# Layer 0's front by halves of the tokens, and the sums over experts 0 to 3 by ScalarE and GpSimd

**Profile.** The page is one execution under the profiler, slowest core; times in us unless marked ns, Lnnn a source line. Parts: engine busy times, 40 slices in busy tenths (PEclk is TensorE's granted clock), DMA queues, the critical chain, the costliest instruction groups (busy, mean ns, idle before and its releaser), DMA issues.

```text
span 204.2 us, 4526 instructions; the slowest of 8 cores (201.1 to 204.2 us)
## 1 busy us (share of the span) xinstructions
PE 177.0 (87%) x1548; PEld 132.9 (65%) x1548; DVE 153.4 (75%) x395; ACT 137.5 (67%) x250; POOL 63.3 (31%) x86
## 2 busy tenths in 40 slices
PE   1097039999889999999999999999999999999971
PEld 0053012444435467987888987999999898787851
DVE  4527189999989999832699999456848728999953
ACT  4055244585368998997889995612785999896930
POOL 8366800432007966224166534110302000000000
PEclk9999755999969999999999999999999999999996
DMA  5622759999940899996035241378732320000000
GB/s 113 189 69 77 190 147 239 313 260 279 266 161 3 124 166 329 230 352 245 5 104 196 112 142 64 105 148 194 234 84 67 80 67 0 0 5 0 3 16 13
DMA packets 21590, 27.53 MB, mean 135 GB/s; under 512 B 4864, under 2 KB 12936, under 8 KB 21568
## 3 DMA queue, kind: packets, MB, share of 16 engines
q1 hardware_dynamic: 18880, 25.92, 46.7%
q10 hardware_dynamic: 2688, 1.32, 2.5%
HBM read 25.62 MB, written 1.61 MB: 133 GB/s over the span
## 4 chain that ended last, share of the span: by engine, by line
PE 75%; DVE 11%; issue 3%; POOL 3%; ACT 3%; ACTq 2%; DMA 2%; DVEq 0%; POOLq 0%
PE ps L895 20%; PE ps L878 13%; PE ps L882 7%; PE ps L817 7%; PE ps L797 5%; PE ps L750 3%; PE ps L653 3%; DVE maxq L1425 3%; PE ps L785 2%; PE ps L647 2%; PE ps L757 2%; PE ps L740 2%; DMA front<-in_front 2%; ACTq L547 1%; PE ps L764 1%
## 5 line engine op out<-in xcount | busy, mean ns | idle before, releaser
L895 PE MATMUL ps<-w2s,mid 128*128 128x128 f32 x384 | 51.2, 278 | 0.1
L895 PEld LDWEIGHTS ps<-w2s,mid 128*128 128x128 f32 x384 | 47.2, 192 | 3.4 <-issue 2.0
L1251 POOL TENSOR_TENSOR ssm<-ssm 128x512 f32<-128x512 f32 x16 | 25.5, 1596 | 28.8 <-DVE ssm L1507 28.4
L878 PE MATMUL ps<-h2T,w1s 128*128 128x256 f32 x128 | 32.8, 387 | 0.0
L1079 ACT ACTIVATE mid<-ps,rest 128x256 f32<-128x256 f32 x64 | 26.3, 480 | 5.9 <-PE ps L895 3.0
L1425 DVE TENSOR_REDUCE maxq<-ps 128x2 f32<-128x256 f32 (+3 forms) x32 | 24.9, 818 | 1.5 <-PE ps L750 1.4
L1023 ACT ACTIVATE probs_all<-ps 128x768 f32<-128x768 f32 (+1 forms) x24 | 20.4, 880 | 6.5 <-PE ps L785 6.3
L878 PEld LDWEIGHTS ps<-h2T,w1s 128*128 128x128 f32 x128 | 21.7, 190 | 3.6 <-ACT mid L1079 0.5
L971 ACT ACT_TABLE_LOAD x17 | 21.8, 1283 | 1.6 <-PEq L1695 1.3
L1568 DVE SCALAR_TENSOR_TENSOR acc<-ps,wts,acc 128x128 f32<-128x128 f32 x46 | 14.5, 345 | 10.4 <-PE ps L895 8.8
L1501 DVE TENSOR_TENSOR_SCAN ssm<-ssm,bc_mem 128x512 f32<-128x512 f32 x16 | 19.8, 1248 | 0.1
(11 more groups left out here) (203 smaller groups left out, 258.9 us busy)
## 6 DMA issues: line engine op xcount, KB each, us to landing
bc_mem<-scr_bc SPq DMA_DIRECT2D x16, 512.0 KB, 9.4
w1s<-in_w SPq DMA_DIRECT2D x16, 256.0 KB, 7.6
w2s<-in_w SPq DMA_DIRECT2D x16, 256.0 KB, 8.5
bias_kT<-scr SPq DMA_DIRECT2D x4, 1024.0 KB, 16.7
stack_words<-scr_parts SPq DMA_DIRECT2D x24, 64.0 KB, 2.6
stack_words<-scr_parts ACTq DMA_DIRECT2D x12, 64.0 KB, 3.6
rest<-in_rest SPq DMA_DIRECT2D x1, 472.0 KB
scr_parts<-kpart SPq DMA_DIRECT2D x3, 128.0 KB, 2.0
```

The lines of the kernel that those rows point to most:

```text
L878: ins = nc.tensor.matmul(ps[:, bank, 0:HW], w1s[:, e, tile(n % FT)], h2T[:, half(a)], start=True, stop=True)
L895: ins = nc.tensor.matmul(ps[:, out_bank(l, a, e), tile(i)], mid[:, m + P * i:m + P * (i + 1)], w2s[:, e, ft, :], start=(ft == 0 and i == 0 ...
L1251: nc.gpsimd.tensor_tensor(y, y, h_buf[:, m % SB, :], ALU.add).then_inc(y_added, 1)
```

**Starting point.**

| what | before |
|---|---|
| time, median of 3 runs | 206.1 us (205.82 to 228.72) |
| the profiled execution: its own time, its span | 205.99 us, 204.2 us |
| spans of the eight cores | 201.1 to 204.2 us |
| busy: PE, DVE, ACT, POOL | 177.0, 153.4, 137.5, 63.3 us |

**Task.**

```python
xn = layernorm(x)                                 # x: (4, 512, 128)
s = selective_scan(xn) @ Wout.T                   # 16 states
h = ln(xn); q, k, v = h @ Wq + bq, h @ Wk + bk, h @ Wv + bv     # 16 heads of 8
a = softmax(causal(q @ k.T / sqrt(8))) @ v @ Wo + bo + xn
h2 = ln(a)
w = softmax over the top 2 of 8 of (h2 @ Wr + br)
mid = gelu(einsum("bsd,edf->bsef", h2, e_w1) + e_b1)            # F = 512
moe = einsum("bse,bsed->bsd", w, mid @ e_w2 + e_b2)
x = x + s * silu(moe + a)
# layer 1: biased attention at fixed offsets, gated, and a top-2 mixture of 8 experts
```

**Patch.**

- Layer 0's normalization of rows, key and query projections, splits into parts, and writes of the parts to DRAM are done for each half of the tokens (256 columns) in turn, and were done for all 512 columns at once. `queries0` is laid out with the half outermost; the 24 stacking transfers stay, each waits for the part of its own half alone.
- For experts 0 to 3 of layer 0, ScalarE copies the product times the routing weight out of PSUM to `part_sum` (two buffers, in the memory of `kpart[2]` and `qpart[2]`), and GpSimd adds it to `acc`. Experts 4 to 7 stay with VectorE. The bank of the product is free after ScalarE's copy.
- The lists of all engines are new, over both layers. ScalarE's has 15 table loads and had 17. The PSUM banks of most steps are new too.

```diff
@@ -30,108 +30,112 @@
 SMALL_BANK = 5
+SHARED = 4
...
-        front:0 table:1 pads:0 pads:1 rates turnhh:0 turnhh:1 norm qk:0 turnx:0 part:0,0,0,0 kmid:0 qmid:0 bc
-        part:0,0,0,1 stk:0,0,0,0,0 stk:0,0,0,0,1 part:0,0,0,2 stk:0,0,0,0,2 stk:0,1,0,0,0 stk:0,0,0,1,0 bias:1
-        stk:0,1,0,0,1 stk:0,0,0,1,1 stk:0,0,0,2,0 bias:3 delta stk:0,1,0,2,0 stk:0,1,0,1,0 stk:0,1,0,0,2 stk:0,1,0,1,1
-        dA:0 dA:1 dA:2 dA:3 turn:0,0,0 turn:0,0,1 unit:0,0 unit:0,1 dA:4 turn:0,0,2 unit:0,2 unit:0,3 unit:0,4 dA:5
-        osb:0,0,0 osb:0,0,1 unit:0,5 turn:0,0,3 unit:0,6 osb:0,0,2 unit:0,7 dA:6 osb:0,0,3 turn:0,1,0 unit:0,8
...
+        front:0 table:1 pads:0 pads:1 rates turnhh:0 norm qk:0,0 turnhh:1 kmid:0,0 part:0,0,0,0 qk:0,1 qmid:0,0
+        part:0,0,0,1 stk:0,0,0,0,0 stk:0,0,0,0,1 part:0,0,0,2 stk:0,0,0,0,2 stk:0,0,0,1,0 stk:0,0,0,1,1 turnx:0
+        stk:0,0,0,2,0 qmid:0,1 bias:1 part:0,1,0,0 part:0,1,0,2 bc delta kmid:0,1 part:0,1,0,1 stk:0,1,0,0,0 bias:3
+        stk:0,1,0,0,1 stk:0,1,0,0,2 dA:0 dA:1 dA:2 turn:0,0,0 dA:3 stk:0,1,0,1,0 stk:0,1,0,2,0 turn:0,0,1
+        stk:0,1,0,1,1 unit:0,0 turn:0,0,2 unit:0,1 unit:0,2 unit:0,3 turn:0,0,3 osb:0,0,0 unit:0,4 osb:0,0,1 dA:4
...
+        table:2 mm1:0,0,0 mm1:0,0,1 mm1:0,0,2 mm1:0,0,3 mm1:0,0,4 mm1:0,0,5 mm1:0,0,6 mm1:0,0,7 table:0 rexp:0,0
+        osb:0,1,3 dA:9 dA:10 table:2 mm1:0,0,8 mm1:0,0,9 mm1:0,0,10 mm1:0,0,11 add:0,0,0 add:0,0,1 mm1:0,0,12
+        mm1:0,0,13 mm1:0,0,14 mm1:0,0,15 table:0 dA:11 dA:12 table:2 mm1:0,0,16 mm1:0,0,17 mm1:0,0,18 flatT:0,1
+        mm1:0,0,19 mm1:0,0,20 mm1:0,0,21 mm1:0,0,22 mm1:0,0,23 mm1:0,0,24 mm1:0,0,25 mm1:0,0,26 mm1:0,0,27 wT:0
+        mm1:0,0,28 mm1:0,0,29 attnorm:1 mm1:0,0,30 mm1:0,0,31 turnh:1 table:0 dA:13 add:0,0,2 add:0,0,3 dA:14 dA:15
+        rexp:0,1 table:2 mm1:0,1,0 mm1:0,1,1 mm1:0,1,2 mm1:0,1,3 mm1:0,1,4 mm1:0,1,5 mm1:0,1,6 mm1:0,1,7 wT:1
+        mm1:0,1,8 mm1:0,1,9 mm1:0,1,10 mm1:0,1,11 mm1:0,1,12 mm1:0,1,13 upd:0,0 mm1:0,1,14 mm1:0,1,15 mm1:0,1,16
...
     "POOL": """
-        consts qzero norm bias:1 bias:11 pads klast:0 bias:13 residual ystart mparts:0,0,0 mparts:0,0,1 mparts:0,0,2
-        stC:0 mparts:0,0,3 stC:1 mparts:0,1,0 mparts:0,1,1 unit:0,10 unit:0,11 mparts:0,1,2 attout:0,0 stC:2 stC:3
-        unit:0,14 unit:0,15 mparts:0,1,3 unit:0,18 unit:0,19 stC:4 stC:5 stC:6 stC:7 unit:0,22 qclear unit:0,23 stC:8
-        attout:0,1 stC:9 stC:10 stC:11 stC:12 stC:13 stC:14 stC:15 norm1:0 q2:1,0 klast:1,0 norm1:1 q2:1,1 klast:1,1
+        consts qzero norm:0 norm:1 bias:1 bias:11 klast:0,0 pads bias:13 residual ystart klast:0,1 mparts:0,0,0
+        mparts:0,0,1 mparts:0,0,2 mparts:0,0,3 mparts:0,1,0 mparts:0,1,1 unit:0,10 unit:0,11 mparts:0,1,2 unit:0,14
+        unit:0,15 stC:0 stC:1 mparts:0,1,3 attout:0,0 unit:0,18 unit:0,19 stC:2 stC:3 qclear unit:0,22 unit:0,23 stC:4
+        stC:5 stC:6 stC:7 stC:8 stC:9 attout:0,1 stC:10 add:0,0,0 add:0,0,1 stC:11 add:0,0,2 add:0,0,3 stC:12 stC:13
+        stC:14 stC:15 add:0,1,0 add:0,1,1 norm1:0 add:0,1,2 add:0,1,3 q2:1,0 klast:1,0 norm1:1 q2:1,1 klast:1,1
     """,
...
     "DVE": """
-        zeros bvec norm:0,0 norm:0,1 norm:1 hh:0 hh:1 norm:2 rates projv:0,0 qhead:0 kres:0 qk:0 bias:12 q2:0
-        projv:0,1 bias:2 bias:4 dt bias:5,0 bias:5,1 max:0,0 max:0,1 max:0,2 max:0,3 max:0,4 stB:0 max:0,5 scan:0
-        stB:1 max:0,6 scan:1 stB:2 stC:0 max:0,7 max:0,8 stC:1 max:0,9 max:0,10 scan:2 out:0,0,0 stB:3 max:0,11
-        out:0,0,1 max:0,12 max:0,13 max:0,14 out:0,0,2 max:0,15 out:0,0,3 max:0,16 max:0,17 max:0,18 scan:3 max:0,19
...
+        zeros bvec norm:0,0 norm:0,1 norm:1,0 norm:1,1 hh:0 rates hh:1 norm:2 kres:0,0 projv:0,0 qhead:0,0 qk:0,0
+        bias:12 kres:0,1 q2:0,0 qhead:0,1 projv:0,1 qk:0,1 q2:0,1 bias:2 max:0,0 max:0,1 dt max:0,2 max:0,3 max:0,4
+        max:0,5 max:0,6 max:0,7 stB:0 stB:1 scan:0 bias:4 stB:2 out:0,0,0 max:0,8 max:0,9 max:0,10 max:0,11 bias:5,0
+        max:0,12 out:0,0,1 bias:5,1 max:0,13 max:0,14 max:0,15 max:0,16 out:0,0,2 max:0,17 scan:1 max:0,18 scan:2
+        out:0,0,3 max:0,19 stB:3 max:0,20 max:0,21 stC:0 stC:1 max:0,22 max:0,23 attout:0,0 scan:3 stC:2 stB:4 stC:3
+        scan:4 out:0,1,0 stC:4 stB:5 stB:6 scan:5 route:0,0 stC:5 stB:7 scan:6 stB:8 stC:6 scan:7 wts:0,0 stC:7 stB:9
+        out:0,1,1 scan:8 scan:9 out:0,1,2 stC:8 stB:10 out:0,1,3 stC:9 scan:10 attout:0,1 stB:11 stC:10 scan:11 b2:0
+        stB:12 stC:11 scan:12 route:0,1 stC:12 stB:13 wts:0,1 scan:13 add:0,0,4 add:0,0,5 stC:13 stB:14 stB:15
+        add:0,0,6 scan:14 add:0,0,7 scan:15 stC:14 stC:15 b2:1 upd:0,0 norm1:0 normal1:0 own:0 projv:1,0 qk:1,0
...
@@ -236,14 +240,15 @@
 
         PAIRS = H // 2
         stack_words = sb("stack_words", [P, 2, PAIRS * T // 2])
-        keys0, queries0 = (stack_words[:, b, :].bitcast(BF16).rearrange("p (t c) -> p t c", t=PAIRS) for b in range(2))
-        keys1 = stack_words[:, 0, :].bitcast(BF16).rearrange("p (t b c) -> p t b c", t=PAIRS, b=HALVES)
+        keys0 = stack_words[:, 0, :].bitcast(BF16).rearrange("p (t c) -> p t c", t=PAIRS)
+        queries0 = stack_words[:, 1, :].bitcast(BF16).rearrange("p (b t c) -> p b t c", t=PAIRS, b=HALVES)
+        keys1 = stack_words[:, 0, :].bitcast(BF16).rearrange("p (b t c) -> p b t c", t=PAIRS, b=HALVES)
...
@@ -459,6 +465,8 @@
                     pe.wait_ge(osb_ready[l], G * pvs[l][s[2]][0] + pvs[l][s[2]][1] + 1)
                 elif kind == "mm1":
                     pe.wait_ge(mid_ready[l], mid_chunk(*s[1:]) + 1)
+                elif l == 0 and s[3] // FT < SHARED:
+                    pe.wait_ge(scaled, SHARED * s[2] + s[3] // FT + 1)
                 else:
...
@@ -515,20 +530,15 @@
 
         def part_scr(l, a, qk, part):
 
-            return (scr_parts0[qk, part, a] if l == 0 else
-                    scr_parts1[a, part, :, 0:HW] if qk else scr_parts1[a, part, :, HW:HW + P])
+            return scr_parts0[qk, part, a] if l == 0 else scr_parts1[qk][a, part]
 
         def part_out(engine, issue, l, a, qk, part):
 
             engine.wait_ge(((q_head, q_mid, q_last), (k_head, k_mid, k_last))[qk][part][l], a + 1)
             src = (qpart, kpart)[qk][part]
-            if l == 0:
-                issue(scr_parts0[qk, part].rearrange("h p c -> p h c"), src[:].rearrange("p (h c) -> p h c", h=HALVES))\
-                    .then_inc(part_written[qk][part], 16)
-                return
-            if a:
-                engine.wait_ge(part_written[qk][part], 32)
-            issue(part_scr(1, a, qk, part), src[:, (queries(1, a), half(a))[qk]]).then_inc(part_written[qk][part], 16)
+            if l or a:
+                engine.wait_ge(part_written[qk][part], 16 * (HALVES * l + a))
+            issue(part_scr(l, a, qk, part), src[:, half(a) if qk else queries(l, a)]).then_inc(part_written[qk][part], 16)
...
-                def all_keys():
-                    pe.wait_ge(hT_ready, HALVES)
+                def first_keys(a):
+                    pe.wait_ge(hT_ready, a + 1)
                     pe.wait_ge(pads_ready[0], 3)
-                    bank_wait(pe, ("kproj", 0))
-                    nc.tensor.matmul(ps[:, bank_of[("kproj", 0)], :], wkp[:], hT[:], start=True, stop=True)\
+                    bank_wait(pe, ("kproj", a))
+                    nc.tensor.matmul(ps[:, bank_of[("kproj", a)], 0:HW], wkp[:], hT[:, half(a)], start=True, stop=True)\
                         .then_inc(qk_ps[0], 1)
 
-                def all_queries():
-                    nc.tensor.matmul(ps[:, bank_of[("kproj", 0)] + 1, :], wqp[:], hT[:], start=True, stop=True)\
+                def first_queries(a):
+                    nc.tensor.matmul(ps[:, bank_of[("kproj", a)] + 1, 0:HW], wqp[:], hT[:, half(a)], start=True, stop=True)\
                         .then_inc(qk_ps[0], 1)
 
...
+
+                def scale_product(l, a, e):
+                    k = SHARED * a + e
+                    act.wait_ge(mid_used[0], FT * (E * a + e + 1))
+                    act.wait_ge(w_ready[0], a + 1)
+                    if k >= 2:
+                        act.wait_ge(acc_done[0], E * ((k - 2) // SHARED) + (k - 2) % SHARED + 1)
+                    for i in range(HT):
+                        ins = nc.scalar.activation(part_sum[k % 2][:, i, :], ps[:, out_bank(0, a, e), tile(i)], ACT.Copy,
+                                                   scale=wts[0][:, HT * a + i, e:e + 1])
+                    ins.then_inc(scaled, 1)
...
-                def norm():
+                def norm(a):
 
                     pool.wait_ge(pool_const, 2)
-                    pool.wait_ge(var_ready[0], 1)
-                    nc.gpsimd.tensor_tensor(rstd0, ve0, minus_half[:].rearrange("p (n a) -> p n a", n=2), ALU.pow)\
+                    pool.wait_ge(var_ready[0], a + 1)
+                    nc.gpsimd.tensor_tensor(rstd0[:, :, tiles(0, a)], ve0[:, :, tiles(0, a)],
+                                            minus_half[:].rearrange("p (n a) -> p n a", n=2)[:, :, tiles(0, a)], ALU.pow)\
                         .then_inc(rstd_ready[0], 1)
 
```

(87 more changed lines are left out.)

182 lines of the change are left out of this document (79 added, 103 removed).

**Estimate beforehand.** Bounds taken: the wait for stacked keys and queries, then VectorE's maxima, with TensorE full from 75 to 105 us. Sum: 206.1 - 3.5 (idle time) - 0.7 (additions) = 201.9 us, 8 in 10 between 198.5 and 206.3.

**After the run.** Slower: a run takes 7.0% more time than it did.

| | before | after |
|---|---|---|
| time, median | 205.99 us (4 runs, 205.82 to 228.72) | 220.32 us (4 runs, 219.93 to 221.09) |
| profiled execution: its own time, its span | 205.99 us, 204.2 us | 219.99 us, 218.2 us |
| spans of the eight cores | 201.1 to 204.2 us | 210.5 to 218.2 us |

The ratio is 1.0703, with a 95% interval of 1.0661 to 1.0746: the change makes the kernel 14.5 us slower.

A forecast was written before the change was run, and what follows sets the result against it.

The forecast's parts named there:

- the start of the maxima: Front of layer 0: first score maxima start at 26 to 27 us, 4 to 5 us earlier, needing 12 of 24 stack transfers.
- if the work behind moves forward as a block: Condition on the forecast sum: everything behind the front moves earlier together, so nearly all the gain to 201.9 us comes from there.
- the 3.5 us that were to come back: VectorE's idle time between 16 and 31 us: 3.5 of 5.5 us regained as its bias work moves among the maxima.
- the terms for the additions: Experts: VectorE gives up 16 additions, 5.5 us, counted as 0.7 us; ScalarE's 16 copies, some 0.3 us each, add 5 us.
- The rival: From 75 to 105 us: ScalarE's copies delay gelus, banks stay taken, TensorE starves 5 us, front's gain lost: 207.5 us; no separate chance.

**Why the prediction was wrong.**

The forecast was 201.9 us from 206.1; measured were 220.3.

**The main cause: the new lists up to the last score maximum, together with the split front, start the experts late, 11.8 us later with the change (83.8 us instead of 72.0, medians over the cores; on the slowest cores 86.9 instead of 73.3).** The kernel with the new lists up to the last maximum, the old lists behind it and all additions on VectorE took 219.2 us, 1.0613 of the kernel before, and started the experts at 81.8 us. So 12.7 of the 14.5 us are there without any scaled copy and without any new list behind. With the new lists only up to the first half's last maximum it took 210.6 us (1.0202), 4.2 us over. The other 8.5 us come with the lists of the second half's maxima.

What stands in them is read from the traces. The last maximum itself comes no later than before (67.9 us against 67.7); what comes later is the first half's attention output, on which its norm and then the experts wait. Its input is ready at 64.9 us, 60.9 before: the last division that it needs stands behind the nineteenth maximum in VectorE's list and stood behind the sixteenth. Then it waits for its place, behind the last maximum and not four maxima ahead of it, and starts 5.4 to 5.7 us after the copy of its input, 1.2 to 1.7 before: at 70.3 us in the median, 62.3 before. From it to the first expert product are 13.4 us, 9.7 before, of which GpSimd's masks hold some 3: cut to 4 of 128 columns they left 10.5. The three parts, 4.0, 4.0 and 3.8 us, make up the 11.8. Of the two kernels above that change back to the old lists part of the way, the one with 210.6 us has the attention output in its old place: its last maximum comes 4.5 us later than in the other, and its experts 5.7 us earlier. That speaks for the place; but no run moves this step alone, so its share in the time stays open.

**Right: the start of the maxima.** 26 to 27 us was forecast, and they start at 24.4 to 26.7 us, 4.4 us earlier in the median.

**Wrong: "if the work behind moves forward as a block", and with it the 3.5 us that were to come back.** This is the step that failed. The first half's maxima need half of the keys and moved; the second half's need the rest, whose last write stands behind three loads of 512 KB on SyncE's queue. It lands 7.1 to 11.4 us after its issue, and only then is the last stacking transfer issued; 0.09 us after that has landed, the maxima start, on every core. They begin at 40.7 to 46.8 us, at 41.8 to 43.6 before, so the gain of the front is gone there, and on the slowest core 2.8 us are lost besides. The idle time of VectorE was not filled but grew: on core 0 it idles 9.8 of the 57.8 us between the first maximum and the first expert, before 2.3 of 42.4.

Nor did the split front bring anything in the old lists: with it alone the kernel took 212.0 us, and 207.3 us once the second half's write no longer waited for the landing of the first's. That wait in series on the queue's list, 4 us there, stands in the diff, and I had not counted it; in the change it is not felt, as other work lies between the two writes. Those two kernels do both halves of each step side by side, so their first half could gain little.

**Wrong, but without weight: the terms for the additions.** 0.7 us were to come back from VectorE. The kernel without the copies, but with the old lists behind the last maximum, took 219.2 us, 1 to 2 us below the change, and with copies and additions cut to 4 of 128 columns the kernel took 221.0 us: nothing there either way that these runs can tell. A scaled copy took 368 to 376 ns, the estimate was 300; with 15 table loads of 1283 ns, 2.6 us less than before, ScalarE came out 2.5 us busier (140.0 against 137.5 us), which nothing felt.

**The rival had the side and not the mechanism.** It held that ScalarE's copies would keep the product banks taken and starve TensorE for 5 us among the experts, with the front's gain lost as well, at 207.5 us; its own terms add up to some 211 us (206.1 and 5). From the first expert to the end the change takes 131.5 us, before 130.8. TensorE starves ahead of the experts, between 72 and 87 us, where ScalarE is 10.65 of 15 us busy and GpSimd 13.39. Put into the old lists, where ScalarE had to wait for the products of expert 2 before it could take up the attention again, the copies and additions did cost 10.4 us (222.3 against 212.0), but in a place that I chose.

**What to carry to other kernels.**

When a stage is split so that its first half can start early, follow the second half as far as the first: it can't begin before its last transfer lands, and what is queued ahead of that decides when. And when lists are laid out anew, find the one step that opens the next stage and see what now stands ahead of it; here the last maximum came as early as before in the median, and the step that should have stood ahead of it came 8 us later. A split also turns one write into two on the same semaphore; look for the wait that keeps the two apart, since in a queue with one list everything behind it waits too, unless the list puts other work between the two writes. Measure a rearrangement at marks along the path (first maximum, last maximum, first expert): four marks showed at once that 131 us of the kernel had not changed, which the busy shares of whole engines hide.

**What the runs showed of the hardware.**

- After the change a 64 KB stack transfer of SyncE's queue lands in 2.3 us in the median of the run, and two issued behind 512 KB loads of the same queue took 7.1 and 9.3 us, with up to 386 GB/s moving. The last 64 KB write of key parts took 7.1 to 11.4 us on the eight cores behind three such loads, and 2.0 to 3.2 us in the kernel whose list puts it ahead of them.
- GpSimd's mask of 128x256 took 488 ns in the mean before and 667 after (shortest 401 ns in both), and its scan addition 1596 and 1704. The Trainium skill, GPSIMD Engine Reference, "Key points", says that GpSimd shares its SBUF interfaces with VectorE and contends with instructions of two SBUF inputs. The trace agrees so far: after the change the seven masks of 850 ns and more lie for 69% or more of their time beside VectorE's scan steps, of the nine others, of 401 to 430 ns, five beside none of them. No run here takes VectorE's work away to show it.
- With the new lists the cores spread: their spans lie 3.1 us apart before and 7.7 us after, and the start of the second half's maxima 1.8 and 6.1 us.
